# Experts' rows loaded in 32x32 blocks and turned by VectorE, weights rounded by ScalarE, four banks for the up products

### What does this kernel compute?

```python
attn_out = layer_norm(residual, attn_nw, attn_nb)              # residual: (4096, 256)
combine, dispatch = top1_gate(attn_out, wg, capacity)          # 8 experts, 512 slots each
dispatched = einsum('sec,sm->ecm', dispatch, attn_out)         # a token's row to its expert's slot
h = gelu(einsum('ecm,emi->eci', dispatched, inter_w) + inter_b)       # 256 -> 1024
expert_out = einsum('eci,eim->ecm', h, output_w) + output_b           # 1024 -> 256
moe_out = einsum('sec,ecm->sm', combine, expert_out)
rh = gelu(attn_out @ res_inter_w + res_inter_b)                # a dense MLP of the same size
res_mlp_out = rh @ res_output_w + res_output_b
coef = softmax(attn_out @ res_coef)
out = res_mlp_out * coef[:, :1] + moe_out * coef[:, 1:] + residual
```

### What does the change do?

The 256 values of each row and its two marks are loaded apart. The values come in 8 transfers of 32 partitions each, as blocks of 32x32 (runs of 128 bytes), so that one VectorE transpose of 32x32 blocks over 128x1024 gives the turned rows in `aT`; ScalarE then scales `aT` in place. TensorE's 8 transposes go. ScalarE makes the rounded weights, VectorE only the low parts. In an expert the up products go round four banks, the two `side` banks being free. For expert 0 VectorE turns the rows after piece 5 of the dense chunk ahead of it, and for the others after piece 2 of the expert ahead.

```diff
-UP_BANKS = 2
+UP_BANKS, UP_BANKS_EXPERT = 2, 4
...
+    def up_bank(self, k, banks):
+        return (self.up_ps + self.side)[k % banks]
+
+    def up(self, pe, c, k, w1_hi, w1_lo, first, banks):
         nc = self.nc
-        if not (first and k < UP_BANKS):
-            pe.wait_ge(self.gelu_done, c * NK + (k - UP_BANKS + 1))
-        bank = self.up_ps[k % UP_BANKS]
+        if k < UP_BANKS:
+            if not first:
+                pe.wait_ge(self.gelu_done, c * NK + (k - UP_BANKS + 1))
+        elif k >= banks:
+            pe.wait_ge(self.gelu_done, c * NK + (k - banks + 1))
+        bank = self.up_bank(k, banks)
...
-            i = self.nc.scalar.activation(to, self.up_ps[k % UP_BANKS][:], ACT.Gelu_apprx_tanh, bias=bias)
+            i = self.nc.scalar.activation(to, self.up_bank(k, banks)[:], ACT.Gelu_apprx_tanh, bias=bias)
...
-        self.rows = flat[:, end - 2 * n - TT * ROW:end - 2 * n].rearrange("p (t d) -> p t d", d=ROW)
-        self.w_in, self.rows_in = w_in, rows_in
+        self.blocks = flat[:, end - 2 * n - TT * ROW:end - 2 * n - TT * (ROW - D)]
+        self.marks = flat[:, end - 2 * n - TT * (ROW - D):end - 2 * n].rearrange("p (t d) -> p t d", t=TT)
...
-        self.in_rows = slots_in.rearrange("(c t p) d -> c p t d", t=TT, p=P)
+        self.in_marks = slots_in[:, D:ROW].rearrange("(c t p) d -> c p t d", t=TT, p=P)
+        self.in_blocks = slots_in[:, 0:D].rearrange("(c n j) (k q i) -> c q j k n i", n=CH // DH, j=DH, k=KD, i=DH)
...
     def load_rows(self, sp, e, waits):
+
         for sem, value in waits:
             sp.wait_ge(sem, value)
-        sp.dma_start(self.rows, self.in_rows[e]).then_inc(self.rows_in, 16)
+        sp.dma_start(self.marks, self.in_marks[e]).then_inc(self.marks_in, 16)
+        for q in range(P // DH):
+            to = self.blocks[q * DH:(q + 1) * DH, :].rearrange("p (k n i) -> p k n i", k=KD, i=DH)
+            for k in range(KD):
+                sp.dma_start(to[:, k], self.in_blocks[e, q, :, k]).then_inc(self.rows_in, 16)
...
+    PARTS = 16 * KD * P // DH
...
+    def weight_piece(k):
+
+        HALF = NK // 2
+        later, k = k // NK, k % NK
+        half, q = k // HALF, k % HALF
+        return k % W_RING, half, later, feed.raw1[:, half, :, q * P:(q + 1) * P], feed.raw2[:, half, q, :]
...
         def split_w(e, k):
 
-            HALF = NK // 2
-            n = e * NK + k
-            k, e = k % NK, e + k // NK
-            r, half, q = k % W_RING, k // HALF, k % HALF
-            if k % HALF == 0:
-                dve.wait_ge(feed.w_in[half], (e + 1) * 32)
-            a1, a2 = feed.raw1[:, half, :, q * P:(q + 1) * P], feed.raw2[:, half, q, :]
-            v.tensor_copy(ew1[0][:, r, :, :], a1)
-            v.tensor_copy(ew2[0][:, r, :], a2).then_inc(s["e_hid"], 1)
-            dve.wait_ge(s["e_hid"], n + 1)
+            r, _, _, a1, a2 = weight_piece(k)
+            dve.wait_ge(s["e_hid"], e * NK + k + 1)
             v.tensor_tensor(ew1[1][:, r, :, :], a1, ew1[0][:, r, :, :], ALU.subtract)
             v.tensor_tensor(ew2[1][:, r, :], a2, ew2[0][:, r, :], ALU.subtract).then_inc(s["e_split"], 1)
 
         def tokens_of(e):
 
-            dve.wait_ge(feed.rows_in, (e + 1) * 16)
-            marks = feed.rows[:, :, D]
-            v.tensor_copy(weight[:], feed.rows[:, :, D + 1])
+            dve.wait_ge(feed.marks_in, (e + 1) * 16)
+            marks = feed.marks[:, :, 0]
+            v.tensor_copy(weight[:], feed.marks[:, :, 1])
             v.tensor_scalar(vacant[:], marks, 0.0, None, ALU.is_equal).then_inc(s["token_chain"], 1)
             dve.wait_ge(s["token_chain"], e * 2 + 1)
             v.scalar_tensor_tensor(vacant[:], mem["spare"][:, 0:TT], 1.0, vacant[:], ALU.add,
                                    ALU.mult).then_inc(s["token_chain"], 1)
             dve.wait_ge(s["token_chain"], e * 2 + 2)
             v.scalar_tensor_tensor(token[:], marks, -1.0, vacant[:], ALU.add, ALU.add).then_inc(s["token_read"], 1)
+
+        def turn_slots(e):
+
+            dve.wait_ge(feed.rows_in, (e + 1) * PARTS)
+            v.transpose(aT[:].rearrange("p k n -> p (k n)"), feed.blocks).then_inc(s["e_turned"], 1)
...
+                if k == 2 and not last:
+                    turn_slots(e + 1)
...
-            if k == 0:
-                dve.wait_ge(s["scattered"], 16 * NT)
             split_w(0, k)
 
-        mlp_before_experts(first_late - 1, {6: [lambda: first_weights(0), lambda: tokens_of(0)], 7: [lambda: first_weights(1)]})
+        mlp_before_experts(first_late - 1, {5: [lambda: turn_slots(0)], 6: [lambda: first_weights(0), lambda: tokens_of(0)],
+                                            7: [lambda: first_weights(1)]})
...
-        def slots_T(e, first=False):
+        def slots_T(e):
             act.wait_ge(s["e_turned"], e + 1)
-            if not first:
-                act.wait_ge(m.x_split, e + first_late)
             for kd in range(KD):
-                i = nc.scalar.activation(aT[:, kd, :], m.side[kd][:], ACT.Identity, bias=shift[kd], scale=gain[kd])
+                i = nc.scalar.activation(aT[:, kd, :], aT[:, kd, :], ACT.Identity, bias=shift[kd], scale=gain[kd])
             i.then_inc(s["e_aT_ready"], 1)
+
+        def round_w(e, k, first=False):
+
+            r, half, later, a1, a2 = weight_piece(k)
+            if k % (NK // 2) == 0:
+                act.wait_ge(feed.w_in[half], (e + later + 1) * 32)
+            if first:
+                act.wait_ge(s["scattered"], 16 * NT)
+            else:
+                act.wait_ge(m.down_done, (e + first_late) * NK + (k - W_RING + 1))
+            nc.scalar.copy(ew1[0][:, r, :, :], a1)
+            nc.scalar.copy(ew2[0][:, r, :], a2).then_inc(s["e_hid"], 1)
 
         def expert(e, last=False):
             for k in range(NK):
-                m.gelu(act, e + first_late, k, vecT[:, bass.ds(e * NK + k, 1)], False)
+                m.gelu(act, e + first_late, k, vecT[:, bass.ds(e * NK + k, 1)], False, UP_BANKS_EXPERT)
                 if k == 4 and not last:
                     slots_T(e + 1)
-
-        mlp(first_late - 1, {7: [lambda: slots_T(0, True)]})
+                if not (last and k + W_AHEAD >= NK):
+                    round_w(e, k + W_AHEAD)
+
+        mlp(first_late - 1, {6: [lambda: round_w(0, 0, True)], 7: [lambda: slots_T(0), lambda: round_w(0, 1, True),
+                                                                   lambda: round_w(0, 2, True), lambda: round_w(0, 3, True)]})
...
-        def turn_slots(e, first=False):
-            pe.wait_ge(feed.rows_in, (e + 1) * 16)
-            if not first:
-                pe.wait_ge(s["e_aT_ready"], e)
-            for kd in range(KD):
-                for t in range(TT):
-                    i = nc.tensor.transpose(m.side[kd][:, t * P:(t + 1) * P], feed.rows[:, t, kd * P:(kd + 1) * P],
-                                            mem["id32"][:])
-            i.then_inc(s["e_turned"], 1)
-
-        def expert(e, last=False):
+        def expert(e):
             def expert_weights(pe, k, is_up):
                 r = k % W_RING
                 if is_up:
                     pe.wait_ge(s["e_split"], e * NK + (k + 1))
                 return (lambda kd: ew1[0][:, r, kd, :]), (lambda kd: ew1[1][:, r, kd, :]), ew2[0][:, r, :], ew2[1][:, r, :]
-            m.tensor_chunk(pe, e + first_late, expert_weights, False, None if last else {EARLY: lambda: turn_slots(e + 1)})
-
-        m.tensor_chunk(pe, first_late - 1, weights, False, {5: lambda: turn_slots(0, True)})
+            m.tensor_chunk(pe, e + first_late, expert_weights, banks=UP_BANKS_EXPERT)
```

More of the change, by code:

```diff
@@ L282, in split_x_lo @@
         self.nc.vector.tensor_tensor(self.x_lo[:], source, self.x_hi[:], ALU.subtract).then_inc(self.x_split, 1)
-    def up(self, pe, c, k, w1_hi, w1_lo, first):
+    def up_bank(self, k, banks):
+        return (self.up_ps + self.side)[k % banks]
+    def up(self, pe, c, k, w1_hi, w1_lo, first, banks):
         nc = self.nc
-        if not (first and k < UP_BANKS):
-            pe.wait_ge(self.gelu_done, c * NK + (k - UP_BANKS + 1))
-        bank = self.up_ps[k % UP_BANKS]
+        if k < UP_BANKS:
[4 more added lines that the diff above has]
+        bank = self.up_bank(k, banks)
         n = 0
@@ L296, in up, with gelu @@
         last.then_inc(self.up_done, 1)
-    def gelu(self, act, c, k, bias, first):
+    def gelu(self, act, c, k, bias, first, banks=UP_BANKS):
         act.wait_ge(self.up_done, c * NK + (k + 1))
@@ L332, in down, with tensor_chunk @@
             last.then_inc(self.down_done, 1)
-    def tensor_chunk(self, pe, c, weights, first=False, beside=None, by_tile=False):
+    def tensor_chunk(self, pe, c, weights, first=False, beside=None, by_tile=False, banks=UP_BANKS):
         for s in range(NK + AHEAD):
@@ L341, in tensor_chunk @@
                 w1_hi, w1_lo, _, _ = weights(pe, s, True)
-                self.up(pe, c, s, w1_hi, w1_lo, first)
+                self.up(pe, c, s, w1_hi, w1_lo, first, banks)
```

(22 more changed lines are left out.)

### Where does the old version spend its time?

The page is one execution under the profiler, slowest core; times in us unless marked ns, Lnnn a source line. Parts: engine busy times, 40 slices in busy tenths (PEclk is TensorE's granted clock), DMA queues, the critical chain, the costliest instruction groups (busy, mean ns, idle before and its releaser), DMA issues.

```text
span 1182.3 us, 32181 instructions
## 1 busy us (share of the span) xinstructions
PE 1159.9 (98%) x13005; PEld 911.6 (77%) x13005; DVE 882.0 (75%) x1928; ACT 686.3 (58%) x999; POOL 272.4 (23%) x322
## 2 busy tenths in 40 slices
PE   7999999999999989999999999999999999999998
PEld 6888899989989857555464564558888989998987
DVE  6877568888876787877779777667855468788774
ACT  4545445455444467887877778774554454545543
POOL 3661721122112000001000000006525502223322
PEclk9999999999999999999999999999999999999999
DMA  9702235343403455140552122016104315646522
GB/s 285 222 1 94 95 108 164 113 155 127 144 18 110 72 92 74 21 91 3 90 75 48 28 48 46 2 38 149 55 19 157 121 54 161 168 112 155 127 51 54
DMA packets 145006, 110.82 MB, mean 94 GB/s; under 512 B 73132, under 2 KB 132856, under 8 KB 144888
## 3 DMA queue, kind: packets, MB, share of 16 engines
q1 hardware_dynamic: 135672, 92.27, 30.3%
q0 software_dynamic: 9216, 16.85, 6.3%
HBM read 57.59 MB, written 34.73 MB: 78 GB/s over the span
## 4 chain that ended last, share of the span: by engine, by line
PE 89%; DVE 6%; issue 2%; ACT 1%; POOL 1%; DMA 0%; ACTq 0%; DVEq 0%; SPq 0%; POOLq 0%
PE f_up L294 29%; PE f_down L326 10%; PE f_down L327 10%; PE f_down L328 10%; PE a_cx L1564 8%; PE a_S L1543 8%; PE a_dn L1576 4%; PE a_misc L1500 2%; PE a_misc L1460 2%; PE f_side L1148 1%; DVE a_probs L1855 1%; PE f_side L1066 1%; DVE a_dd L1827 1%; PE f_side L1075 1%; ACT a_probs L1657 1%
## 5 line engine op out<-in xcount | busy, mean ns | idle before, releaser
L305 ACT ACTIVATE f_h<-f_up,vecT 128x512 f32<-128x512 f32 x256 | 176.6, 690 | 380.2 <-PE f_up L294 377.6
L1657 ACT ACTIVATE a_probs<-a_S 128x1024 f32<-128x1024 f32 (+3 forms) x320 | 273.2, 900 | 53.8 <-PE a_S L1547 25.7
L315 DVE TENSOR_TENSOR f_h_lo<-f_h,f_h_hi 128x512 fp32r<-128x512 f32 x256 | 176.2, 690 | 131.1 <-ACT f_h_hi L305 130.5
L1855 DVE TENSOR_TENSOR a_probs<-a_probs 128x2048 f32<-128x2048 f32 (+2 forms) x78 | 147.4, 1890 | 43.2 <-ACT a_probs L1657 34.6
L305 ACT ACTIVATE f_h_hi<-f_up,vecT 128x512 fp32r<-128x512 f32 x256 | 174.6, 682 | 0.0
L1564 PE MATMUL a_cx<-a_probs,a_V 128*32 128x512 f32 (+3 forms) x1280 | 150.0, 529 | 0.2 <-DVE a_heads L1840 0.2
L326 PE MATMUL f_down<-f_w_hi,f_h_hi 128*128 128x256 f32 x512 | 145.4, 284 | 0.3 <-DVE f_h_lo L315 0.3
L327 PE MATMUL f_down<-f_w_lo,f_h_hi 128*128 128x256 f32 x512 | 144.3, 282 | 0.0
L328 PE MATMUL f_down<-f_w_hi,f_h_lo 128*128 128x256 f32 x512 | 144.1, 281 | 0.0
L326 PE MATMUL f_down<-f_ew_hi,f_h_hi 128*128 128x256 f32 x512 | 143.3, 280 | 0.0
L327 PE MATMUL f_down<-f_ew_lo,f_h_hi 128*128 128x256 f32 x512 | 142.9, 279 | 0.0
(11 more groups left out here) (194 smaller groups left out, 2254.1 us busy)
## 6 DMA issues: line engine op xcount, KB each, us to landing
f_aT_all<-in_L_ffn_inter_w SPq DMA_DIRECT2D x32, 512.0 KB, 3.9
f_aT_all<-in_L_ffn_output_w SPq DMA_DIRECT2D x32, 512.0 KB, 4.7
slots_in<-f_zeros SPq DMA_DIRECT2D x16, 516.0 KB, 11.3
f_aT_all<-slots_in SPq DMA_DIRECT2D x16, 516.0 KB, 4.5
out<-x_all SPq DMA_DIRECT2D x9, 512.0 KB, 3.3
x_all<-in_L_attn_x SPq DMA_DIRECT2D x8, 512.0 KB, 8.9
moe_rows<-f_zeros SPq DMA_DIRECT2D x8, 512.0 KB, 8.5
a_moe<-moe_rows SPq DMA_DIRECT2D x6, 512.0 KB, 4.7
```

The lines of the kernel that those rows point to most:

```text
L305: i = self.nc.scalar.activation(to, self.up_ps[k % UP_BANKS][:], ACT.Gelu_apprx_tanh, bias=bias)
L315: nc.vector.tensor_tensor(lo, h, hi, ALU.subtract).then_inc(self.h_split, 1)
L1657: nc.scalar.activation(probs[:, q % P_RING, hp * 2:hp * 2 + 2, lo:CH], S[hp][:, :, lo:CH], ACT.Exp).then_inc(exp_done[hp], 1)
L1855: v.tensor_tensor(total, total, probs[:, (q + 1) % P_RING, :, lo:CH], ALU.add).then_inc(s["summed"], 1)
```

### How long did it take before?

| what | value |
|---|---|
| time, median of 3 runs | 1184.04 us |
| span of the profiled execution | 1182.3 us |
| PE busy, PEld busy | 1159.9 us (98%), 911.6 us (77%) |
| DVE busy, ACT busy, POOL busy | 882.0, 686.3, 272.4 us |
| chain that ended last, by engine | PE 89%, DVE 6%, issue 2%, ACT 1%, POOL 1% |
| stretch 227 to 340 us (experts only): PE, DVE, ACT busy | 112.95, 96.38, 54.96 us of 113 |
| same stretch: granted clock, DMA share | 1.00, 0.39 |
| six up matmuls of one piece, on the chain | 1.39 us |
| one weight piece on DVE: two casts, two subtractions | 0.29, 0.29, 0.42, 0.42 us |
| rows of one expert (516.0 KB), issue to landing | 4.5 us median, x16 |

### What did the forecast say?

The prediction took TensorE to bound the kernel in the experts, so whatever leaves its queue is saved. It summed 1184.0 - 12.6 + 6 + 1 to about 1178 us, range 1171 to 1189 us.

### Did it help?

Change in run time: +0.32%.

| | kernel before | changed kernel |
|---|---|---|
| time, median | 1184.01 us (1183.69 to 1184.33, 6 runs) | 1187.51 us (1186.68 to 1188.81, 6 runs) |
| span of the profiled execution | 1182.3 us | 1184.9 us |
| PE, DVE, ACT busy | 1159.9, 882.0, 686.3 us | 1149.2, 842.3, 759.1 us |
| mean granted clock | 1.000 | 0.997 |

The ratio is 1.0032, with a 95% interval of 1.0022 to 1.0043: slower, where faster was forecast. TensorE has 10.7 us less to do, and the kernel takes 3.5 us more.

What follows compares the result with a forecast made beforehand.

Steps and rivals of the forecast that it cites:

- TensorE bounds the experts: In the experts TensorE has no gap; removing eight transposes saves 0.79 us in each of 16 experts, 12.6 us at most.
- the four banks let this gain through: Experts' up products: third would end at 286.57 us, first low part is ready at 286.31 us; down product in time.
- ScalarE and VectorE carry their new shares under TensorE's time: Per expert ScalarE gets about 6 us more, VectorE loses 3 to 4 us; both stay under TensorE's 22.4 us.
- The 6 us given back at expert 0 of the first half: First up product starts near 172.5 us, some 6 us later: rows land near 168 us, then about 4.7 us of work.
- The 1 us given back at expert 0 of the second half: Rows are asked for long before; only the longer line of ScalarE and VectorE work costs about 1 us.
- The strongest way to slower: 128-byte runs at 60 ns or more overfill each expert's 22.4 us: about 1205 us; slower by over 0.2% had 0.17.

### Why the direction was wrong

The main cause: in the second half VectorE waits for an expert's stores in the middle of the next expert, and with the change that wait reached TensorE. With this wait alone, and what stands behind it in the program, moved from piece 4 to piece 6 of each expert, the changed kernel takes 1175.63 us in place of 1187.51 us, and the experts of its second half 22.43 us in place of 24.20 us.

How it came about, step by step:

- The change took work off VectorE, so it finished its early pieces sooner, and SyncE, which waits for them, began to ask for 1 MB of weights 1.06 us after the start of the last adding store's issue; before, 1.74 us after (1049.19 and 1050.93 us). The store then took 5.6 us to land, where it had taken 4.3 us (1049.19 to 1053.45 us). With the weights asked for one piece later, and the wait left at piece 4, the store landed in 3.7 us, and the kernel took 1176.04 us. The Trainium skill, "DMA: Bandwidth & Descriptors", section "Queues, rings and completion order", says that each DMA engine takes turns among its queues, a packet at a time; that a store on GpSimd's queue is slowed by a load on SyncE's agrees with these numbers.
- The 128-byte runs did not do it. With the rows loaded in one transfer of 1 KB runs the wait for the stores stayed at 4.9 us and an expert of the second half at 24.13 us.
- VectorE's wait stands ahead of the low part of piece 4 in its queue, though that low part has nothing to do with the stores. Stores, wait, down products of pieces 4 to 7, the emptying of the banks and the next stores form a ring, that is a chain of work that closes on itself from one expert to the next, of 24.2 us. TensorE's own work is 22.4 us an expert, so the ring set the pace. Before, TensorE's work with the transposes was 23.3 us an expert, and the ring was hardly longer: an expert took 23.41 us, and 23.31 us with the wait moved; the same move of the wait in the kernel before gave 1183.65 us against 1184.32 us, which cannot be told apart. The first half has the same wait, but there VectorE waited at most 0.8 us for the plain stores, and no matmul waited for a low part there between 180 and 360 us. The Trainium skill, "PSUM — Partial Sum Buffer", section "Engine vs sequencer instructions", calls VectorE's queue strictly first in, first out; this trace agrees, the low part starting 1.00 us after the wait ends, while the gelus that it needs had ended at 1050.5 us, five us earlier.

The forecast's steps, one by one:

- The step that failed is the first: that TensorE bounds the experts, so that whatever leaves its queue is saved, 0.79 us of transposes in each of 16 experts, 12.6 us in all. It held where the ring did not bound: 23.27 us an expert became 22.39 us, 0.88 us less, in the first half, and 22.43 us in the second with the wait moved. In the second half as it was changed, the ring of stores and wait bound, and an expert went from 23.41 to 24.20 us. The gains were added up as if both halves were alike; VectorE's wait for the stores, 16.5 us in the second half's experts of the kernel before, had no term in the sum.
- That the four banks let this gain through held for the larger part of it. With two banks and the wait moved the kernel took 1183.73 us, 8.1 us more than with four, and an expert of the first half 22.94 us: of the 0.88 us, 0.33 us came through without them.
- That ScalarE and VectorE carry their new shares under TensorE's time held as far as busy time goes (80.73 and 85.97 us in 113 us of the first half's experts). ScalarE got 4.7 us more per expert where 6 were forecast, and VectorE lost 2.8 us where 3 to 4 were (before, 54.96 and 96.38 us in 113 us). As an argument it failed: it weighed loads, and what stopped TensorE was the place of one wait in VectorE's queue.
- The 6 us given back at expert 0 of the first half were about right: its first up product starts 5.3 us later than before, in a kernel that stood 0.55 us ahead until then, so 5.9 us in all. The parts were off, and that their sum came out near is luck. The rows landed at 164.6 us and not near 168 us, 6.8 us after the first request: they had been put at up to 42 ns a packet, and between 157 and 166 us the queue's 4752 packets took about 14 ns each, by an estimate from their share (45.4% of 16 engines for 9 us). From there to the up product it took 6.7 us and not 4.7 us: VectorE had two low parts still to make, and TensorE's last 24 down products took 4.84 us in place of 2.96 us, nearly all of them at half clock. Rows in one transfer of 1 KB runs landed 2.5 us earlier. The sum also counts the 0.79 us of this expert's transposes twice: in the 12.6 us, and in the start of its up product, which they came ahead of in the kernel before.
- The 1 us given back at expert 0 of the second half was about 0.5 us. The changed kernel was 1.22 us ahead at the last cast before it (940.48 against 941.70 us) and 1.46 us ahead at its first up product (967.88 against 969.34 us), 0.24 us gained where 0.79 us of transposes had gone; TensorE waited 0.47 us for the cast.
- The strongest way to slower was put at DMA engines overfilled by the short runs, 1205 us. That did not happen: their share in the experts of the first half rose from 0.39 to 0.48, in the second half from 0.53 to 0.60, and after expert 0 of the first half none waited for its rows.

The range of 1171 to 1189 us holds the time, but the likeliest time, 1178 us, and the direction do not. With what the traces show: at the first up product after expert 0 of the second half the changed kernel is 1.9 us ahead (990.76 against 992.65 us); over the next six experts it loses 6 times 0.8 us and is 2.9 us behind (1136.01 against 1133.13 us); the profiled spans end up 2.6 us apart. With the wait moved in both kernels the change gains 8.0 us, where the forecast's terms make 5.6 us (12.6 - 6 - 1).

### What carries over to other kernels?

Before taking work off the engine that sets the pace, measure every ring that passes through it by way of waits, stores and other engines, not only each engine's load: here a ring had no slack left (23.41 us an expert against 23.31 us with its wait moved), and a change worth 8.0 us without it came out as a loss of 3.5 us. A wait in an in-order queue belongs as far back as its data allow: two pieces later VectorE no longer stood still for the stores. An engine that gets faster also lets the transfers that wait for it start earlier: ask what they then collide with, and place the request where nothing short is in flight.

### What did the runs show of the hardware?

- A store of 128 rows that adds into DRAM took GpSimd 1.5 to 1.9 us to issue. The last of four landed 3.7 us after the start of its issue with no load asked for until it had landed, 4.3 us when 1 MB of loads on another queue was asked for 1.74 us after that start, and 5.6 us when it was 1.06 us. The first half's plain stores took 1.0 to 1.5 us to issue, and VectorE waited at most 0.8 us for them.
- The marks and 512 KB in runs of 128 bytes, in eight transfers issued 0.53 us apart, were there 6.8 us after the first request, of which 4.6 us had passed when the last was issued; with the 512 KB in one transfer of 1 KB runs they were there after 4.3 us. The queue's extra 67,584 packets raised its share from 30.3% to 33.6% of 16 engines' span; by an estimate from these figures that is about 9 ns for each packet more, for the same bytes.
- One VectorE instruction that transposes 128x1024 float32 in 32x32 blocks takes 1.25 us, and rounding 128x256 takes ScalarE 0.41 us where VectorE took 0.29 us.
- After 4.61 us without work TensorE's granted clock was 0.52 over the next 5 us (its lower level, 1.2 GHz, for nearly all of it) and its down products stood 0.21 us apart in place of 0.12 us; from 171 us on it was 1.00 again. After the gap of 2.32 us, with the rows in one transfer of 1 KB runs, the clock over the next 4.4 us was 0.64.

The stretch after the 4.61 us, changed kernel, busy time by stretch (PE, PEld, DVE, ACT, POOL, then the granted clock, DMA share, GB/s):

```profile
166.00:171.00 5.00, 4.47 (x21) 4.48 (x22) 4.90 (x13) 3.28 (x8) 0.00 (x0) 0.52 0.27 30
171.00:176.00 5.00, 5.00 (x26) 4.03 (x25) 3.11 (x9) 2.50 (x6) 0.00 (x0) 1.00 0.58 81
```
